# Layer-wise mixture-of-experts graph kernel: the first batch of each layer gets an order of its own

**Profiler page.** The page is one execution under the profiler, slowest core; times in us unless marked ns, Lnnn a source line. Parts: engine busy times, 40 slices in busy tenths (PEclk is TensorE's granted clock), DMA queues, the critical chain, the costliest instruction groups (busy, mean ns, idle before and its releaser), DMA issues.

```text
span 906.0 us, 17559 instructions
## 1 busy us (share of the span) xinstructions
PE 717.8 (79%) x4806; PEld 519.2 (57%) x4806; DVE 719.8 (79%) x2304; ACT 456.3 (50%) x1049; POOL 575.0 (63%) x544
## 2 busy tenths in 40 slices
PE   3988788882667778976888888885789999999940
PEld 3645444541455667855545545442568999899830
DVE  6577778788967758898678888777988999899884
ACT  4355555436435446554625445434655666666620
POOL 0006666657777777776502777767777877778871
PEclk9999999896879988997999999998899999999985
DMA  9576777724125577872398888734114554546637
GB/s 348 237 255 250 274 276 254 256 79 127 48 73 149 156 205 220 264 233 78 100 393 332 303 324 318 266 110 137 45 53 115 136 152 138 155 119 192 206 114 267
DMA packets 97899, 175.71 MB, mean 194 GB/s; under 512 B 14288, under 2 KB 60368, under 8 KB 97808
## 3 DMA queue, kind: packets, MB, share of 16 engines
q1 hardware_dynamic: 79376, 134.71, 44.5%
q0 software_dynamic: 17280, 35.69, 11.5%
q10 hardware_dynamic: 1152, 4.19, 1.2%
HBM read 122.30 MB, written 52.23 MB: 193 GB/s over the span
## 4 chain that ended last, share of the span: by engine, by line
POOL 35%; PE 25%; DVE 16%; issue 13%; DMA 5%; ACT 5%; SPq 0%; POOLq 0%; DVEq 0%; ACTq 0%
POOL yq L1360 27%; PE bank L686 15%; POOL zq L1349 8%; PE bank L670 3%; PE bank L699 3%; ACT n L473 2%; ACT dif L518 2%; DMA yq<-dif,zrb 2%; DVE zrow L1141 2%; DMA zrb<-zq 2%; PE bank L655 2%; DVE zrow L1142 1%; DMA zrow<-yq 1%; PE bank L798 1%; DVE adj L1300 1%
## 5 line engine op out<-in xcount | busy, mean ns | idle before, releaser
L1349 POOL DMA_INDIRECT zq<-zrow,idx x256 | 262.0, 1023 | 223.2 <-DVE idx L1086 145.8
L686 PE MATMUL bank<-adj,h 128*128 128x512 f32 x512 | 243.2, 616 | 1.1 <-DVE h L1019 1.1
L603 ACT ACTIVATE adj<-bank,b1tab 128x256 f32<-128x256 f32 x426 | 171.3, 474 | 129.9 <-PE bank L798 110.5
L1360 POOL DMA_INDIRECT yq<-adj,zrb x144 | 158.1, 1098 | 46.5 <-issue 42.7
L1360 POOL DMA_INDIRECT yq<-dif,zrb x140 | 154.8, 1106 | 42.7 <-issue 42.1
L798 PE MATMUL bank<-adj,w1mem 128*128 128x256 f16 x1278 | 171.3, 282 | 11.2 <-DVE adj L1283 11.2
L807 PE MATMUL bank<-adj,w2mem 128*128 128x256 f16 x1278 | 166.5, 276 | 1.2 <-DVE adj L1292 1.1
L686 PEld LDWEIGHTS bank<-adj,h 128*128 128x128 f32 x512 | 96.6, 200 | 94.8 <-issue 93.3
L1292 DVE TENSOR_TENSOR adj<-adj 128x512 f16<-128x512 f32 (+1 forms) x142 | 136.7, 963 | 4.9
L798 PEld LDWEIGHTS bank<-adj,w1mem 128*128 x1278 | 121.1, 101 | 29.1 <-issue 14.1
L807 PEld LDWEIGHTS bank<-adj,w2mem 128*128 x1278 | 126.2, 99 | 17.5 <-issue 2.6
(11 more groups left out here) (205 smaller groups left out, 809.4 us busy)
## 6 DMA issues: line engine op xcount, KB each, us to landing
adj<-in_adj_dram SPq DMA_DIRECT2D x60, 1024.0 KB, 9.6
zrb<-zq SPq DMA_DIRECT2D x142, 130.0 KB, 2.3
yin<-yq SPq DMA_DIRECT2D x18, 512.0 KB, 6.8
xs<-x SPq DMA_DIRECT2D x16, 512.0 KB, 5.4
xin<-xs SPq DMA_DIRECT2D x12, 512.0 KB, 7.7
adj<-yq SPq DMA_DIRECT2D x10, 512.0 KB, 5.8
xin<-in_x_dram SPq DMA_DIRECT2D x8, 512.0 KB, 6.8
zq<-zrow,idx POOLq DMA_INDIRECT x256, 2.8
```

The costliest lines, as they stand in the source:

```text
L603: ins = act.activation(stage[l].h32[k][:, 256 * c:256 * c + 256], hid_ps[k][c // 2][:, 256 * (c % 2):256 * (c % 2) + 256], ACT.Gelu, bias= ...
L686: ins = pe.matmul(acc[hf][:, :], h[j][:, t, 0:D], adjs[(b + l) % 2][:, t, 512 * hf:512 * hf + 512], start=(t == 0), stop=(t == T - 1))
L1349: pool.indirect_dma_start(out=zq[l], out_offset=bass.IndirectOffsetOnAxis(ap=idx[b % 2][:, t, k:k + 1], axis=0), in_=zrow[b % 2][:, t, k, ...
L1360: pool.indirect_dma_start(out=yq[l], out_offset=bass.IndirectOffsetOnAxis(ap=zr[i % ZRING][:, s, D:D + 1].bitcast(u32), axis=0), in_=stage ...
```

**Starting point.**

| what | before |
|---|---|
| median of the timed runs | 908.12 us |
| lowest | 904.89 us |
| the profiled execution, its own time | 907.76 us |
| its span in the profile | 906.0 us |
| busy PE / DVE / ACT / POOL | 717.8 / 719.8 / 456.3 / 575.0 us |

**Computes.**

```python
x = x + _L0_gnn_ref(_layernorm(x), adj, ...)   # adj @ (x W + b), leaky relu, gate
x = x + _L0_ffn_ref(_layernorm(x), ...)        # norm, top 2 of 8 experts, H=256
x = x + _L1_gnn_ref(_layernorm(x), adj, ...)   # adj @ (x W + b), prelu
x = x + _L1_ffn_ref(_layernorm(x), ...)        # top 2 of 8 experts, norm, H=512
```

**Patch.** Parameters are loaded behind the first x instead of ahead of it, and the first norm of batch 0 is issued ahead of the preparations. In both layers turn 1 gets its own order on VectorE: the second norm of batch 0 alone, then its routing, then the evacuation of batch 2, the rows, the statistics of batch 3, the places of batch 0 (one turn earlier), and the first norm of batch 3. TensorE computes the ranks of batch 0 at the end of turn 1. In layer 1 the results for batch 2 are loaded before the wait for all tiles of layer 0, and the exponential's table is fetched ahead. In turn 0 the evacuation of batch 1 is issued among the norm of batch 2.

```diff
+def first_call(n):
+    return n + (n >= 3)
+def second_call(n):
+    return n + 3 + (n >= 1)
...
-            sp.dma_start(par[:, :], params).then_inc(s_par, 16)
...
                 if l == 0:
                     load_x(0, 0)
+                    sp.dma_start(par[:, :], params).then_inc(s_par, 16)
...
                 else:
-                    tiles_back(0, NTILES)
                     load_results(2, 0)
                     load_results(2, 1)
+                    tiles_back(0, NTILES)
...
                     ln1(1, 1)
+                    fetch_table(ACT.Exp, 3)
...
+                    if b == 1:
+                        routing_exp(l, 0)
                     acc_evac(l, b, 1)
-                    if b >= 1:
+                    if b >= 2:
                         routing_exp(l, b - 1)
...
+                    if b == 1:
+                        hp_rows(l, 0, (1, 2))
                     go(0, 2)
...
-                    if b >= 2:
+                    if b >= 3:
                         ranks(l, b - 2)
-                    if b >= 1:
+                    if b >= 2:
                         hp_rows(l, b - 1, (1, 2))
...
                     hp_rows(l, b, (0,))
+                    if b == 1:
+                        ranks(l, 0)
                     go(15, 16)
...
-                    write(first_norm(0, 0))
                     prepare_routers()
-                    write(first_norm(0, 1))
+                    write(stats_1(0, 1))
                 write(h_evac(0))
+                if l == 0:
+                    bn[0][0].sync()
+                    write(norms(y, 1, None, nrm[0]))
...
-                    if b >= 2:
+                    if b >= 3:
                         write(route_2(b - 2))
                     if second:
                         combine(b - 1, (0, 1, 2))
+                    if b == 1:
+                        if l == 0:
+                            write(gate(0))
+                        cmb.sync()
+                        cmb.end()
+                        write(stats_2(0), *([route_0(0)] if l == 0 else []))
+                        bn[l][1].sync()
+                        write(norms(y, None, 0, nrm[l]))
+                        write(route_1(0))
+                        write(h_evac(2))
+                        hT_evac(1, 0)
+                        write(rows(0))
+                        write(stats_1(l, 3))
+                        write(route_2(0))
+                        bn[l][0].sync()
+                        write(norms(y, 3, None, nrm[l]))
+                        continue
...
+                    if b == 0:
+                        write(norms(y, 2, None, nrm[l]), h_evac(1))
+                        continue
...
+            write(first_norm(0, 0))
             dve.wait_ge(s_par, 16)
             prepare()
```

More of the change, by code:

```diff
@@ L121, in moe_gnn @@
         padtab = sb("padtab", [P, E], i32)
-        warm = sb("warm", [P, 3])
+        warm = sb("warm", [P, 4])
         base, tid = sb("base", [P, E]), sb("tid", [P, T * TOPK])
@@ L470, in normalise @@
             def normalise(y, i, n, dst, src):
-                act.wait_ge(y.nrm, NRM_ALL[y.l] * (n + 3 * i) + NRM_RATE[y.l])
+                act.wait_ge(y.nrm, NRM_ALL[y.l] * (first_call, second_call)[i](n) + NRM_RATE[y.l])
                 for t in range(T):
@@ L558, in graph @@
                 if l == 0:
+                    act.wait_ge(s_prep, NPREP)
                     weights_hi(0, 0)
@@ L633, in _ @@
             fetch_table(ACT.Exp, 0)
-            act.wait_ge(s_prep, NPREP)
             for l in range(2):
@@ L746, in graph @@
                         pe.wait_ge(LY[0].y_done, NTILES)
+                    if b >= 3:
+                        ranks(l, b - 2)
                     if b >= 2:
-                        ranks(l, b - 2)
-                    if b >= 1:
                         hp_rows(l, b - 1, (1, 2))
@@ L864, in _, with norms @@
             tt_ = V.tensor_tensor
-            def norms(y, m, first, second, steps):
+            def norms(y, n1, n2, steps):
+                first, second = n1 is not None, n2 is not None
+                m = first_call(n1) if first else second_call(n2)
+                assert not (first and second) or m == second_call(n2)
                 a, c = (0 if first else 1), (2 if second else 1)
@@ L891, in norms @@
                 steps.sync()
[L892 to L895, removed]
+                if first and n1 >= 1:
+                    dve.wait_ge(y.norm[0], n1)
+                if second and n2 >= 1:
+                    dve.wait_ge(y.norm[1], n2)
                 v, t, r = (x[:, a:top, :] for x in (ln_v, ln_t, ln_r))
@@ L913, in norms @@
                 if first:
-                    steps.put(tt_(std[:, m % 4, :], ln_v[:, 0, :], ln_r[:, 0, :], ALU.mult))
-                    steps.put(V.tensor_scalar(means[:, m % 4, :], mv[:, 0, 0, :], 0.5, None, ALU.mult))
+                    steps.put(tt_(std[:, n1 % 4, :], ln_v[:, 0, :], ln_r[:, 0, :], ALU.mult))
+                    steps.put(V.tensor_scalar(means[:, n1 % 4, :], mv[:, 0, 0, :], 0.5, None, ALU.mult))
                 steps.end()
@@ L994, in first_norm @@
                 bn[l][0].sync()
-                yield from norms(LY[l], n, True, False, nrm[l])
+                yield from norms(LY[l], n, None, nrm[l])
             def graph(l):
@@ L1044, in route_1 @@
                         r1.begin(n)
-                    dve.wait_ge(y.nrm, NRM_ALL[l] * (n + 4))
+                    dve.wait_ge(y.nrm, NRM_ALL[l] * (second_call(n) + 1))
                     br = br0f[:, :] if l == 0 else col("br1")
@@ L1100, in combine @@
                         dve.wait_ge(y.h_done, 3 * b + 3)
-                        dve.wait_ge(y.nrm, NRM_ALL[l] * (b + 1))
+                        dve.wait_ge(y.nrm, NRM_ALL[l] * (first_call(b) + 1))
                         if l == 1:
@@ L1176, in graph @@
                         bn[l][1].sync()
-                    if first or second:
-                        write(norms(y, b + 2, first, second, nrm[l]))
-                    write(*([route_1(b - 1)] if second else []), *([h_evac(b + 1)] if b < NB - 1 else []),
+                    if b == 0:
+                        write(norms(y, 2, None, nrm[l]), h_evac(1))
+                        continue
+                    write(norms(y, b + 2 if first else None, b - 1, nrm[l]))
+                    write(route_1(b - 1), *([h_evac(b + 1)] if b < NB - 1 else []),
                           *([first_tables(l)] if b - 2 == EARLY_B - 1 else []))
-                    if second:
-                        write(rows(b - 1))
+                    write(rows(b - 1))
                 last = NB - 1
@@ L1192, in graph @@
                 bn[l][1].sync()
-                write(norms(y, NB + 2, False, True, nrm[l]))
+                write(norms(y, None, last, nrm[l]))
                 write(route_1(last))
```

**After the run.** Change in run time: +1.3%.

The changed kernel takes 918.08 us (median, 916.66 to 919.26), against 906.5 us for the kernel before; the ratio is 1.0134 with a 95% interval of 1.0105 to 1.0162. It is slower, by more than the measurement is uncertain and by less than 2%. One of the four runs of the kernel before took 1855.98 us, the other three 900.23 to 908.12 us; the ratio goes by the fast runs alone and is not the quotient of the two medians. The profiled execution took 919.02 us with a span of 916.7 us.

What follows compares the result with a forecast made beforehand. The prediction took the phase of the graph pipeline, through the sixth batch's places, to bound the kernel. Its terms -2 +2 -4 +2 gave 2 us less, with a little more from batch 0's places: 905 us against 908.12, between 899 and 911.

Steps and rivals of the forecast that it cites:

- what bounds the kernel: GpSimd's sends in each layer: the sixth batch's places set the end, so only the graph pipeline's phase counts.
- little more: Turn 2: batch 0's places leaving it gain a little beyond the 2 us sum; no separate size given.
- 2 us at the start: Layer 0's start: with x ahead, the first norm begins about 2 us sooner than 6.69 us, and the chain follows.
- 4 us at layer 1's start: Layer 1's start: VectorE's 4.14 us and TensorE's 3.75 us idle are one chain, so about 4 us gained.
- turn 1's tail: Turn 1, VectorE: batch 3's statistics, the places and a norm ahead of the last hT; 2 us delay per layer.
- Part of it fills earlier idle time: Turn 1, VectorE: part of the added work falls into existing idle time, leaving 2 us delay in each layer.
- worst case: Both layers: tail delays hT by 1.65 + 3.2 us, places 1.5 us more, layer 1's start gain held back; about 914 us.

**Why the prediction was wrong.**

The prediction was 905 us (899 to 911), slightly faster; the kernel took 918.08 us, and 914.40 us when run again, against 906.5 and 905.55 us before. In what follows turn b is the stretch in which TensorE aggregates batch b, hT is the activated result of an aggregation, which VectorE writes and TensorE multiplies next, and the tail is the work that the change puts ahead of turn 1's last hT: statistics of batch 3, places of batch 0, first norm of batch 3.

**The main cause.** The change computes the statistics and the first norm of batch 3 at the end of turn 1, apart from the second norm of batch 0 and ahead of the last hT that TensorE waits for. With these two put back and everything else of the change kept, the kernel took 898.5 us, 1.1% less than before (ratio 0.9891, interval 0.9861 to 0.9922). The two were put back together, so no run shows how the loss divides between them. With turn 1's new order alone on the old kernel it took 922.0 us (1.0181, 1.0126 to 1.0235).

**Right: what bounds the kernel.** The prediction said that the first batch's early sends are worth nothing, because GpSimd waits for the sixth batch's places and then sends almost without a break, so that only the phase of the graph pipeline counts. The runs agree. With the early places and sends kept and only the statistics and the norm put back the kernel took 898.5 us, and with turn 1 wholly put back 899.7 us, which can't be told apart; so the "little more" that the prediction added for batch 0's places leaving turn 2 doesn't show either. From the send of the sixth batch to the last send of expert results it took 250.4 to 254.8 us in layer 0 and 279.6 to 282.5 us in layer 1, in all eight traces. In the first trace of the changed kernel layer 1 was 9.3 us late at the sixth batch's sends and 10.9 us late at the last send: nothing of it was recovered.

**Right, and a little small: the gains.** The prediction had 2 us at the start and 4 us at layer 1's start. The first statistics began 2.3 us earlier (4.37 against 6.69 us). Six traces have this start: in four the last hT of turn 0 came at 42.9 to 43.4 us, against 45.25 us before, and in two the gain was lost again (45.1 and 45.2 us), as the first matmuls of the aggregation took 3.78 us in place of 1.98. At layer 1's start 5.6 us were gained: from the last send of layer 0 to layer 1's last hT of turn 0 it took 16.5 us instead of 22.1. With turn 1 put back as a whole, all these parts together made the kernel 7.8 us faster (899.7 against 907.5, ratio 0.9898, interval 0.9822 to 0.9973).

**Wrong: the size of turn 1's tail.** The prediction let the tail delay turn 1 by 2 us in each layer, as part of it would fill idle time. The failed step is "Part of it fills earlier idle time. I put the delay at 2 us in layer 0 [...] and at 2 us in layer 1". From the last hT of turn 0 to that of turn 1 layer 0 lost 3.9 us (27.3 against 23.4), and layer 1 lost 8.4 us (29.9 against 21.5). Three things were missed:

- The statistics of batch 3 in layer 1 are not the 1.65 us of layer 0. They begin with two additions of expert results of 2.48 us together, 4.1 us in all. With the places (1.6 us) and the norm (3.2 us) the tail is 8.8 us. This could be read before: the same additions and statistics of batch 2 stood in layer 1's turn 0.
- In layer 1 the tail fills no idle time, but leaves more of it. The tail stands behind the rows of batch 0, while VectorE's idle time lies ahead of them: with the statistics gone from there it waited 3.57 and 1.60 us for TensorE's matmuls of batch 2, 5.17 us in all, against 0.35 and 1.47 us before. The engines' order is fixed, so work that stands behind a wait can't fill it. The 8.4 us are, by the two traces, 3.4 us of this idle time, 3.0 us for the split norm and 1.6 us for the places, and 0.4 us of small gaps. The places were not lost time: they only moved here from behind the hT, and the kernel with the places early and the rest put back lost nothing.
- TensorE had run out of work. In layer 1 it ended its aggregation at 490.7 us and the hT began at 497.7, so that its wait grew from 2.44 to 7.79 us. The 2.44 us in the trace of before were the sign that there was no slack here.

**Splitting the norm is pure cost.** A norm is a chain of small operations, most of them waiting for the last. In layer 1 the first norm alone (8 elements per partition) took 3.2 us and the second alone (up to 16) 3.3 us, and both jointly (up to 24) 3.5 us, as single operations took 0.17 and 0.18 us. Two separate norms thus pay almost twice. The Trainium skill, page "VectorE: DVE Perf Modes", section "The TRN2 errata — SBUF-src ops pay a fixed extra latency per instruction", says that such operations pay a fixed cost each, so that small tiles pay it per tile. These durations agree.

**The release alone helps little.** With the last hT hoisted ahead of this tail in both layers the kernel took 911.2 us (1.0043, 1.0006 to 1.0079), against 914.4 us (1.0082, 1.0061 to 1.0103) for the changed kernel, measured at another time; the intervals overlap. TensorE then waited 4.48 us in layer 1 for the normed batch 3 instead, whose norm ends the tail. That VectorE's time in the tail is what is paid is the reading that fits both runs; it was not tried apart.

**Where the layers stand.** With turn 1 put back in layer 1 only the kernel took 904.1 us (0.9971), so layer 0's turn 1 costs 4.4 us beside the 899.7 us with both put back (with intervals that overlap), and layer 1's some 10 us (1.0082 less 0.9971 is 1.1%). The prediction's own worst case gave 914 us: 1.65 and 3.2 us of tail and 1.5 us for the places in both layers, with the gain at layer 1's start held back. That its number is the measured one is in part luck. The gain was not held back, and layer 1's tail cost more than this case had for it. Nor is 914 us the sum of its terms: 12.7 us of delay on 908.12 us make 914.8 us only with both gains taken off. The case was left outside the range with no number against it.

In the first trace of the changed kernel layer 0 was some 4 us later at the sixth batch than in the second. Of these, 1.8 us are the first four matmuls of its aggregation (3.78 against 1.98 us) and 0.5 us the sixteen ahead of them (3.86 against 3.37 us). Open is what made them slower in one execution, where the rest arose, and whether the difference between the ratios 1.0134 and 1.0082 comes from it.

**What to carry to other kernels.**

When one stage's work is moved in an in-order program, list what then stands ahead of each release of another engine and add it up with the durations of that very layer, and compare it with the time at which the other engine runs dry. Idle time that lies ahead of the moved work in program order can't pay for it, and grows when the moved work had filled it. Small dependent chains on VectorE are better computed jointly: here the joint norm cost 0.2 to 0.3 us more than a single one, and the split one 3 us more than the joint one.

**What the runs showed of the hardware.**

After TensorE had been idle for 7.79 us in layer 1's turn 1, the granted clock of the next stretch was 0.50 (the 1.2 GHz level), and ten matmuls with the small right side took 2.63 us; with a wait of 0.53 us they took 1.43 us. The windows of that stretch in the changed kernel (start and end, duration, busy time and count of each engine, then granted clock, DMA share, GB/s):

```profile
498.40:501.20 2.80, 2.71 (x11) 2.72 (x12) 1.41 (x7) 2.44 (x7) 2.19 (x3) 0.50 1.01 384
```

The Trainium skill, page "TensorE: Matmul & The Clock Gate", section "What's actually happening", holds that the throttled level is the default and that activity releases it; the trace agrees, as TensorE then worked without a pause and the granted clock was 1.00 again from 505 us on:

```profile
505.00:510.00 5.00, 5.00 (x16) 2.43 (x15) 2.92 (x13) 1.64 (x3) 3.83 (x4) 1.00 1.03 411
```

What I had not expected is how little the idle time decides: after 2.4 us of idle time ahead of the same ten matmuls the granted clock was 0.50 in layer 0 and in layer 1 of the kernel before, but 1.00 in layer 0 and 0.78 in layer 1 (a mean over both levels) of the kernel with turn 1 put back, while the rest of the change stayed. The first two lines are of the kernel before:

```profile
69.30:72.10 2.80, 2.70 (x11) 2.70 (x12) 1.72 (x14) 0.00 (x0) 0.25 (x1) 0.50 1.01 408
488.90:491.60 2.70, 2.66 (x11) 2.66 (x12) 2.56 (x15) 1.16 (x4) 0.35 (x1) 0.50 1.01 410
```
```profile
69.20:70.70 1.50, 1.47 (x11) 1.46 (x12) 1.36 (x11) 0.00 (x0) 0.00 (x0) 1.00 1.08 434
483.10:484.90 1.80, 1.76 (x11) 1.76 (x12) 1.66 (x12) 0.00 (x0) 0.00 (x0) 0.78 1.00 412
```

A slow stretch of this kind costs 1.2 us, and it explains no more than a small part of the loss: the kernel before had it too.
